# Attention block on eight cores: a new order of VectorE's work in the front, more zeros matmuls, and z_lo of batch 1 on two engines

### What does this kernel compute?

```python
x = x + attention(group_norm(x))          # x: (32, 256, 32, 32) f32

def group_norm(v, G=16, eps=1e-5):        # groups along the last axis: 2 columns of 32 each
    g = v.reshape(B, 256, 32, G, 2)
    m, s = mean and variance of g over (1, 2, 4)
    return (g - m) / sqrt(s + eps)

def attention(x):                          # n = 1024 positions, c = 256
    q, k, v = W x + b  for each of the three, x as (b, c, n)
    scores = q^T k + rel^T q               # (b, n, n)
    p = softmax(scores, axis=-1)
    return v p^T                           # out[c, i] = sum_j v[c, j] p[i, j]
```

### What does the change do?

- The front's VectorE order: z_lo of the first half now comes ahead of read_terms (for which Pool's tables wait); 7 of the 16 statistics of batch 1 come before the second half is centred, not after u_add, and 9 at the end instead of 8; the second half's two z_lo come between and behind the two u_add.
- The first 8 statistics of batch 0 come ahead of the copy of the bias vectors.
- TensorE: 3 zeros matmuls instead of 2 once x has landed, and 3 more once 12 of the 16 statistics are done.
- Batch 1: z_lo of the second channel half moves from Pool to VectorE, ahead of the last transpose of batch 0; the first u_add of batch 1 comes ahead of the last turned_low.

```diff
--- before.py
+++ after.py
@@ -183,6 +183,7 @@
 
 
         stats_done = sem("stats_done")
+        stats_near = sem("stats_near")
         first_away = sem("first_away")
         stat_mm = sem("stat_mm")
         within_done = sem("within_done")
@@ -646,7 +647,9 @@
             turn_vectors()
             keep_busy(5)
             pe.wait_ge(x0_in[1], 16)
-            keep_busy(2)
+            keep_busy(3)
+            pe.wait_ge(stats_near, 1)
+            keep_busy(3)
             group_mean(0)
             first_var_within()
             for k in range(KC):
@@ -878,6 +881,8 @@
                                       pair_of_groups(front[:, nb % 2, k], i))
                 if end == STATS:
                     st.then_inc(stats_done, 1)
+                elif nb == 0 and end == STATS - 4:
+                    st.then_inc(stats_near, 1)
 
             def add_chunks(dst, kind, nb):
 
@@ -1070,10 +1075,11 @@
                     invert(0, s)
                     if s == 0:
                         u_add(0, 3)
+                z_low(1, 1)
                 turn(0, 7)
+                u_add(1, 0)
                 turned_low(0, 7)
-                for c in range(KC):
-                    u_add(1, c)
+                u_add(1, 1)
                 v_low(0, 3)
 
             def centre(nb):
@@ -1121,8 +1127,10 @@
                         if kind == "v":
                             v_low(b, c)
 
+            local_stats(0, 0, 8)
             copy_vectors()
-            local_stats(0, 0, STATS)
+            local_stats(0, 8, STATS - 4)
+            local_stats(0, STATS - 4, STATS)
             read_mean(0)
             first_spread()
             centre_half(0)
@@ -1132,25 +1140,24 @@
             scale_half(0)
             take_shift()
             scale_half(1)
-            read_terms()
             a_low()
             z_low_half(0, 0)
             z_low_half(1, 0)
+            read_terms()
             wv_low()
+            local_stats(1, 0, 7)
             for k in range(KC):
                 centre_upper(k)
             for k in range(KC):
                 scale_upper(k)
             for c in range(KC):
                 u_add(0, c)
-            local_stats(1, 0, 8)
-            z_low_half(0, 1)
-            z_low_half(1, 1)
+                z_low_half(c, 1)
             for c in range(KC):
                 first_u_low(c)
             for c in range(2):
                 v_low(0, c)
-            local_stats(1, 8, STATS)
+            local_stats(1, 7, STATS)
             first_batch()
             for b in range(1, B):
                 batch(b)
@@ -1239,7 +1246,6 @@
             centre(1, 1)
             scale_z(1)
             z_low(1, 0)
-            z_low(1, 1)
             u_low(1, 0)
             u_low(1, 1)
             for b in range(1, B):
```

### What does the profiler show before the change?

How to read it: one execution, slowest core, us unless ns; L and a number is a source line. 1 busy time by engine, 2 the same in 40 slices (tenths; PEclk the granted TensorE clock), 3 DMA queues, 4 the chain that set the end, 5 groups by cost and what they waited for, 6 DMA issues and landing times.

```text
span 252.1 us, 3205 instructions; the slowest of 8 cores (250.0 to 252.1 us)
## 1 busy us (share of the span) xinstructions
PE 242.8 (96%) x1205; PEld 204.2 (81%) x1205; DVE 177.9 (71%) x276; ACT 139.0 (55%) x184; POOL 71.2 (28%) x62
## 2 busy tenths in 40 slices
PE   7798999998999999999999999999999999999995
PEld 5697787886888888878878887878888888888994
DVE  0869957677788819787799819777778566868521
ACT  2057367897466446475657446475647665675300
POOL 2030319927425883011124983011122000000000
PEclk9959999999999999999999999999999999999999
DMA  6950403406820720737381720827381818175041
GB/s 178 285 171 1 166 3 55 114 11 157 249 87 0 160 90 3 166 84 167 91 206 41 167 83 3 171 79 170 90 203 40 199 59 202 44 155 164 18 125 42
DMA packets 16500, 28.33 MB, mean 112 GB/s; under 512 B 3938, under 2 KB 4196, under 8 KB 16484
## 3 DMA queue, kind: packets, MB, share of 16 engines
q1 hardware_dynamic: 16480, 28.12, 43.7%
q10 hardware_dynamic: 4, 0.00, 0.0%
HBM read 9.24 MB, written 4.19 MB: 53 GB/s over the span
## 4 chain that ended last, share of the span: by engine, by line
PE 58%; DVE 16%; POOL 9%; ACT 9%; issue 4%; DMA 2%; SPq 1%; DVEq 0%; ACTq 0%; POOLq 0%
PE scores L546 19%; PE sums L587 6%; PE sums L588 6%; PE sums L589 6%; POOL front L1216 3%; DVE pt_lo L995 3%; DVE local L877 3%; POOL rstd L1211 3%; ACT probs L783 3%; ACT probs L776 2%; DVE neg_max L1013 2%; PE scores L533 2%; DVE blocks L1008 2%; ACT pt_hi L764 2%; PE scores L369 2%
## 5 line engine op out<-in xcount | busy, mean ns | idle before, releaser
L776 ACT ACTIVATE probs<-scores,neg_max 128x1024 f32<-128x1024 f32 x32 | 35.6, 1113 | 36.8 <-DVE neg_max L1013 36.8
L1013 DVE TENSOR_REDUCE neg_max<-scores 128x1 f32<-128x1024 f32 x32 | 38.9, 1217 | 13.4 <-PE scores L546 12.8
L995 DVE TENSOR_TENSOR pt_lo<-pt_raw,pt_hi 128x1024 fp32r<-128x1024 f32 x28 | 37.5, 1341 | 14.7 <-ACT pt_hi L764 14.7
L587 PE MATMUL sums<-pt_hi,v_hi 128*128 128x512 f32 x112 | 44.6, 398 | 0.6 <-DVE pt_lo L995 0.6
L1008 DVE STREAM_TRANSPOSE blocks<-probs 128x1024 f32<-128x1024 f32 x28 | 34.8, 1241 | 13.8 <-ACT probs L783 13.6
L588 PE MATMUL sums<-pt_lo,v_hi 128*128 128x512 f32 x112 | 43.8, 391 | 0.0
L589 PE MATMUL sums<-pt_hi,v_lo 128*128 128x512 f32 x112 | 43.7, 390 | 0.0
L783 ACT ACTIVATE probs<-probs,row_inv 128x1024 f32<-128x1024 f32 x31 | 35.7, 1152 | 10.2 <-DVE row_inv L1018 10.2
L1226 POOL TENSOR_TENSOR u_lo<-u_sum,u_hi 128x512 fp32r<-128x512 f32 x14 | 18.1, 1299 | 77.3 <-ACT u_hi L739 77.2
L764 ACT ACTIVATE pt_hi<-pt_raw 128x1024 fp32r<-128x1024 f32 x28 | 29.3, 1050 | 10.4 <-DMA pt_raw<-blocks 10.4
L546 PE MATMUL scores<-z_hi,u_hi 128*128 128x512 f32 x112 | 35.0, 393 | 0.0
(11 more groups left out here) (142 smaller groups left out, 384.6 us busy)
## 6 DMA issues: line engine op xcount, KB each, us to landing
pt_raw<-blocks SPq DMA_DIRECT2D x56, 256.0 KB, 4.7
resid<-in_x SPq DMA_DIRECT2D x8, 512.0 KB, 5.6
out<-resid SPq DMA_DIRECT2D x7, 512.0 KB, 5.1
front<-in_x SPq DMA_DIRECT2D x4, 512.0 KB, 7.9
front<-in_x SPq DMA_DIRECT2D x2, 1024.0 KB, 7.2
out<-resid SPq DMA_DIRECT2D x4, 128.0 KB, 2.0
wq_sb<-in_L_conv_Wq SPq DMA_DIRECT2D x1, 256.0 KB, 6.1
wk_sb<-in_L_conv_Wk SPq DMA_DIRECT2D x1, 256.0 KB, 6.3
```

Of the source, the lines that this page charges most:

```text
L587: pe.matmul(sums[:, c, :], v_hi[:, t, w], pt_hi[:, slot, j, :], start=(t == 0), stop=False)
L776: act.activation(probs[:, s % 2, :].rearrange("p (q t r) -> p q t r", q=QUADS, r=Q32) if by_move else probs[:, s % 2, :], scores[s % 2][:] ...
L995: dve.tensor_tensor(lo, of_tiles(pt_raw[:, h], 2 * quarter), hi.bitcast(F32), ALU.subtract).then_inc(pt_lo_done, 1)
L1013: dve.tensor_reduce(neg_max[:, s % 2:s % 2 + 1], scores[s % 2][:], AX.X, ALU.max, negate=True).then_inc(max_done, 1)
```

### How fast was the old version?

| what | value |
|---|---|
| time, median of 3 | 253.38 us (252.69 to 253.84) |
| time of the profiled execution | 253.85 us |
| span of its slowest core (core 2) | 252.1 us |
| spans of cores 0 to 7 | 250.0, 250.4, 252.1, 250.7, 250.6, 250.4, 250.3, 250.0 us |
| mean granted TensorE clock of cores 0 to 7 | 1.0, 1.0, 0.986, 0.998, 1.0, 1.0, 1.0, 1.0 |
| busy on core 2: PE, DVE, ACT, POOL | 242.8 (96%), 177.9 (71%), 139.0 (55%), 71.2 (28%) us |
| chain that ended last | PE 58%, DVE 16%, POOL 9%, ACT 9%, issue 4% |

### What was expected?

TensorE, busy 96% of the span, was taken as the bound, so gains lie only where it waits or runs slowly. Front 1.2 to 1.5, clock 0.7 and seam 0.6 to 0.9, partly overlapping, give about 2.7 us: 250.7 us, range 249.4 to 252.4.

### Faster or slower?

Run time went down by 1.5%.

The changed kernel takes 249.62 us (median of 4, 249.13 to 250.30) against 253.47 us (median of 4) for the kernel before, timed beside it: ratio 0.9849, 95% interval 0.9828 to 0.9870. The gain is 3.85 us, where 2.7 was forecast; the time lies in the stated range of 249.4 to 252.4. In every listed execution of either kernel the time is about 1.8 us above the span of the slowest core. One of the seven executions of the last experiment's kernel took 280.15 us, with the four cores of one die at a mean clock of 0.81 to 0.84; it is left out of that kernel's median, range and counts.

What follows compares the result with a forecast made beforehand.

Steps and rivals of the forecast that it cites:

- VectorE's subtractions were slowed by Pool: Front: the first two z_lo lose about 1.3 us beside Pool's first table; the new order gains 1.2 to 1.5 us.
- The seam: Passage to batch 1: VectorE makes the second z_lo in 1.3 us and u_add comes earlier, gaining 0.6 to 0.9 us.
- The clock: Ahead of the mean: zeros matmuls close TensorE's idle gap, up to 1.4 us on the slowest core, counted as 0.7 us.
- hardly delay the mean: Front, TensorE: zeros matmuls up to the statistics' end last about as long as four statistics, so barely delay the mean.
- The rival: Delayed u_add and tables, or VectorE's z_lo, cost what was won; 254.5 us with zeros matmuls into the mean; slower: 0.04.

Runs made afterwards that it cites:

- the last experiment's kernel: Changed kernel with the bias-vector copy put back ahead of all statistics and the extra zeros matmuls left out; 251.95 us, ratio 0.9932 to the kernel before.

### Why was the prediction right, and what its sum left out?

The changed kernel took 249.62 us against 253.47. The main cause is the front: everything ahead of the first score tile got shorter, and no core is held back there by a halved TensorE clock any longer. About 2.9 of the 3.85 us lie there: with only the seam (the passage from batch 0 to batch 1) put back the kernel still took 250.61 us. The pieces, walked from before to after by measured kernels: new order behind the first mean and new seam, without the rest, 251.95 us (-1.5); the extra zeros matmuls added, 250.36 us (-1.6); half of the statistics of batch 0 put ahead of the bias copy, 249.62 us (-0.7). The sizes belong to this order of steps: a slowed core costs more once the rest is shorter. On cores at full clock the first step shortened the two stretches that it changes by 2.2 us, but in every execution of it some core's clock fell.

- **VectorE's subtractions were slowed by Pool: right, and the largest single mechanism on a core at full clock.** The prediction put 1.2 to 1.5 us on the order of the front; from the first mean to the first row maximum it was 1.39 us on every undisturbed core (17.65 to 16.26). With that order put back the kernel took 251.33 us, 1.7 us more. With only the 0.28 us read that starts Pool's table put back ahead of the z_lo, it took 250.89 us, and the two z_lo took 2.62 us again instead of 1.28. The Trainium skill, SBUF — State Buffer, "Who interferes with whom", says that a VectorE instruction with two SBUF inputs contends with a GpSimd instruction that reads SBUF, and one with at most one SBUF input, outside the 2-port modes, does not. The traces agree: z_lo reads two SBUF tiles and doubled; seven statistics, with one input, took 1.44 us beside the same table and 1.43 without it, and wvt_lo, which reads PSUM and SBUF, took 0.68 us beside it and without it. The centring of the second half, with two SBUF inputs, now meets the end of the table and took 0.89 instead of 0.74 us, a small price that the prediction did not count.
- **The seam: right.** The prediction gave 0.6 to 0.9 us for sharing the two z_lo of batch 1 between Pool and VectorE and for the earlier u_add. The stretch shrank by 0.79 us, TensorE's wait for the z_lo from 0.83 to 0.28 us, and its wait of 0.18 us for u_sum went. With the seam put back the kernel took 250.61 us, 1.0 us more. Only the two parts together were measured.
- **The clock: the mechanism was right; the size fits the kernel before, and is too small for the new order.** The prediction saw TensorE idle ahead of the mean and one core at a granted clock of 0.50 (the lower level, 1.2 GHz) from 12.5 to 15 us, and counted 0.7 us because "the timed runs need not all have such a core". On that core the stretch from the mean to the first row maximum took 19.54 us instead of 17.65. In one set of 12 executions of the kernel before, 7 had such a core and took 253.60 us, the others 252.80; in another set of 7 it was 4, with 253.49 against 252.89 us. That is 0.6 to 0.8 us where it happens. In the new order, with all statistics behind the bias copy and without the extra zeros matmuls, 6 of 6 executions had such a core. Adding the zeros matmuls there left none in 6 and took the median from 251.95 to 250.36 us, 1.6 us (1.2 by the means, since in two of the six the slowed core ended with the rest). The time is that of the slowest of eight cores, so an event on 8 of 96 cores set the time of more than half of the executions.
- **The zeros matmuls "hardly delay the mean": wrong for the changed kernel.** The prediction compared them with four statistics only. They stand in TensorE's queue behind the turning of the vectors, and where that is late against the statistics they end after the last one: on four of eight cores the mean came 1.02 to 1.17 us behind the last statistic instead of 0.50, on all eight 0.83 us in the mean. With all statistics behind the bias copy again it was 0.50 or 0.51 us on every core, so the delay comes with the early statistics. With the extra zeros matmuls left out three of four executions took 249.18 to 249.39 us, about 0.3 less, which is within the scatter of the times, and the fourth 252.20 with a core at the half clock.
- **A step that the prediction left out: the statistics ahead of the bias copy.** It had the diff line in view and gave it no term. Before, the 16 statistics began at 6.6 to 7.5 us, right behind the copy that waits for TensorE; now half of them begin at 4.1 to 5.8 us. With the copy alone put back first the kernel took 250.36 us, 0.7 us more.
- **The sum.** Forecast: front 1.2 to 1.5, clock 0.7, seam 0.6 to 0.9, together 2.7 us; measured: 3.85 us. Of the missing 1.1 us, 0.7 are the statistics' start. The other 0.4 us are not assigned by any run; the clock's two readings, 0.6 to 0.8 us in the old order and 1.6 in the new one, leave room for them. That the total still fell into the range owes something to the width of the range: its lower end, 249.4 us, is 0.2 us below the measured time. The rival, that the delayed u_add and tables give back what was won, did not occur: what was won ahead of batch 1 was still there at the end, but for 0.1 us.

What stays open: why the clock fell on some cores and not on others with the same idle time, and why such cores were more frequent after the new order behind the mean (9 of 48) than before it (8 of 96 and 4 of 56 in two sets). The first mean, where TensorE idles, is reached by the same instructions in both, so this may be chance.

### What carries over to other kernels?

Before an order of one engine is tuned, look at what each of its operations starts on the others: a read of 0.28 us that released Pool cost the next two VectorE subtractions 1.3 us, and operations with a single SBUF input were the right ones to put beside Pool (seven statistics took 1.44 us there and 1.43 elsewhere). With eight cores count rare events per execution, not per core, and let short idle stretches of TensorE be filled where a fallen clock would land on the path. Filler has a price too when its place in the queue is set by something late; check the distance between the last input and the product that needs it on every core.

### What did the runs show that was not expected?

- The clock fell behind an idle stretch of TensorE on some cores and stayed on others with the same stretch: on core 2 before the change (1.56 us ahead of the mean) the granted clock then was 0.84, 0.50 and 0.50 in the stretches 10 to 12.5, 12.5 to 15 and 15 to 18.5 us, while on core 0, with 1.53 us, it stayed at 1.00. With the idle time cut to 0.39 us (core 2 after the change) or 0.43 us (core 2 with the bias copy first) it stayed up too.
- The interference slows both sides. Pool's two table halves took 2.50 us beside the z_lo and 2.06 us beside the statistics, while the two z_lo took 2.62 us instead of 1.28.
